# Two attention layers on one core: the transposes of the stacks, the scan of x and the scale of layer 1 change their place

### What is the reference?

```python
B, N, C, CK = 8, 64 * 64, 64, 8
# layer 0, for each image of the batch, xf is [N, C]
f = xf @ wf + bf; g = xf @ wg + bg; hh = xf @ wh + bh        # [N, CK], [N, CK], [N, C]
s = einsum('bnk,bmk->bnm', g, f)                             # [N, N]
x1 = gamma0 * einsum('bnm,bmc->bnc', softmax(s), hh) + x
# layer 1
q = x1 @ Wq + bq; k = x1 @ Wk + bk; v = x1 @ Wv + bv         # all [N, C]
energy = einsum('bic,bjc->bij', q, k)
out = gamma1 * einsum('bmn,bnc->bmc', softmax(energy), v) + x1
```

### What does the change do?

The 8 units of an image are worked on in the turn from layer 1 to layer 0, two images ahead, instead of in the first chunk: four of them after three of the last seven products of layer 1, four after the rest, before `turn_back`. Their copies out of PSUM move from VectorE to ScalarE. At the start of the kernel both first images' units come before the first search for maxima. The scan of x (two reductions instead of four) and the scale are worked out by VectorE in the turn as well; the scale takes one matmul in place of two, with coefficients worked out once at the start, and four chained operations in place of six. The work that makes f and g into high and low parts is spread over steps 1 to 4 of layer 1 (of 16), where all of it was in step 1.

```diff
-            def stack(image):
+            def stack(image, after_units=True):
...
                     pool.wait_ge(ready, image + 1)
+                    if after_units and half == 0:
+                        pool.wait_ge(unit_ps, image * UNITS)
...
-            def bound_of_mid(image, bank):
+            def bound_of_qk(image, bank):
 
                 pe.wait_ge(x_abs_ready, image + 1)
-                nc.tensor.matmul(bank[0:C, SQ:SQ + 1], mid_abs[:, :], x_abs[:, :], start=True, stop=True).then_inc(mid_ps, 1)
-
-            def bound_of_qk(image, bank):
-
-                pe.wait_ge(bound_sent, image + 1)
-                nc.tensor.matmul(bank[:, BANK - P:BANK], bound_in[:, :].to_broadcast([C1, P]), wb_abs[:, :],
-                                 start=True, stop=True).then_inc(bound_ps, 1)
+                nc.tensor.matmul(bank[:, 0:1], x_abs[:, :].to_broadcast([P, P]), x_coef[:, :], start=True, stop=True
+                                 ).then_inc(bound_ps, 1)
...
-            def turn_unit(image, n, step):
-
-                if n == 0:
-                    pe.wait_ge(f_stacked, (image + 1) * 4)
-                    pe.wait_ge(g_stacked, (image + 1) * 4)
-                pe.wait_ge(exp0_done, step - 1 + 1 + FREE_ST)
-                turn_stack(n, score_banks[:, 2 * ((step + 1) % 2), :])
...
-                    if i > 0 and unit_of(q, i - 1) is not None:
-                        pe.wait_ge(unit_sb, (image + 1) * UNITS + unit_of(q, i - 1) + 1)
...
-                    if unit is not None:
-                        turn_unit(image + 1, unit, step)
...
+            nc.tensor.transpose(sum_banks[0:C, 0, 0:P], mid_abs[:, :], ident[:, :]).then_inc(coef_ps, 1)
+            pe.wait_ge(coef_sb, 1)
+            nc.tensor.matmul(sum_banks[:, 1, 0:P], mid_t[:, :], wb_abs[0:C, :], start=True, stop=True)
+            nc.tensor.matmul(sum_banks[:, 0, 0:P], bound_in[:, :].to_broadcast([C1, P]), wb_abs[:, :],
+                             start=True, stop=True).then_inc(coef_ps, 1)
+            pe.wait_ge(coef_sb, 2)
...
+                bound_of_qk(image, score_banks[:, 0, :])
+                pe.wait_ge(w1s_ready, image + 1)
+            for image in range(2):
+                pe.wait_ge(f_stacked, (image + 1) * 4)
+                pe.wait_ge(g_stacked, (image + 1) * 4)
+                for n in range(UNITS):
+                    if image * UNITS + n >= 4:
+                        pe.wait_ge(unit_sb, image * UNITS + n - 3)
+                    turn_stack(n, score_banks[:, n % 4, :])
+            pe.wait_ge(unit_sb, 2 * UNITS)
...
-                for u in range(U1 - LAG1, U1):
+                for u in range(U1 - LAG1, NCH):
                     values1(image, T // 2 - 1, u)
+                pe.wait_ge(f_stacked, (ahead + 1) * 4)
+                pe.wait_ge(g_stacked, (ahead + 1) * 4)
+                for n in range(4):
+                    pe.wait_ge(exp1_done, 2 * (image + 1) * STEPS1 - (2 if n < 2 else 0) + FREE_S1)
+                    turn_stack(n, score_banks[:, n, :])
+                pe.wait_ge(unit_sb, ahead * UNITS + 1)
+                bound_of_qk(ahead, score_banks[:, 0, :])
+                for u in range(NCH, U1):
+                    values1(image, T // 2 - 1, u)
+                pe.wait_ge(w1s_ready, ahead + 1)
+                for n in range(4, UNITS):
+                    pe.wait_ge(unit_sb, ahead * UNITS + n - 3)
+                    turn_stack(n, score_banks[:, n - 4, :])
                 turn_back(image)
...
+            def turned_unit(image, n, bank, par):
+                act.wait_ge(unit_ps, image * UNITS + n + 1)
+                dst = f_tr if n % 2 == 0 else g_tr
+                nc.scalar.copy(dst[:, par, (n // 2) * CH:(n // 2 + 1) * CH], bank.bitcast(F16)).then_inc(unit_sb, 1)
...
+                for n in range(4):
+                    turned_unit(ahead, n, score_banks[:, n, :], par)
                 act.wait_ge(pv1_done, (image + 1) * STEPS1 + FREE_E1)
                 for j in range(0, NCH, 2):
                     nc.scalar.copy(o_tr[:, j, :], sum_banks[:, j, :]).then_inc(o_act, 1)
+                for n in range(4, UNITS):
+                    turned_unit(ahead, n, score_banks[:, n - 4, :], par)
...
+            dve.wait_ge(coef_ps, 2)
+            chain.count(nc.vector.reduce_max(x_coef[:, :], sum_banks[:, 1, 0:P], AX_X))
+            chain.link(nc.vector.reduce_max(b_coef_raw[:, :], sum_banks[:, 0, 0:P], AX_X))
+            nc.vector.tensor_scalar(b_coef[:, :], b_coef_raw[:, :], 2.0 ** -100, None, ALU.max).then_inc(coef_sb, 1)
...
+            def scan_x(image):
+                dve.wait_ge(xt_dve[0], (image + 1) * RT)
+                for j in range(SCANS):
+                    cols = slice(j * (N // 2 // SCANS), (j + 1) * (N // 2 // SCANS))
+                    chain.link(nc.vector.tensor_reduce(x_abs2[:, j:j + 1], x_tr[0][:, cols], AX_X, ALU.max,
+                                                       apply_absolute_value=True))
+                nc.vector.reduce_max(x_abs[:, :], x_abs2[:, :], AX_X).then_inc(x_abs_ready, 1)
+
+            def scales(image, par, bank):
                 dve.wait_ge(bound_ps, image + 1)
-                nc.vector.reduce_max(bound_top[:, :], bank[:, BANK - P:BANK], AX_X).then_inc(bound_read, 1)
-
-            def qk_power(image):
-                dve.wait_ge(bound_read, image + 1)
-                chain.link(nc.vector.tensor_scalar(bound[:, :], bound_top[:, :], 2.0 ** -100, None, ALU.max))
+                chain.link(nc.vector.tensor_tensor(bound[:, :], bank[:, 0:1], b_coef[:, :], ALU.add))
                 chain.link(nc.vector.tensor_scalar(pow2[:, :].bitcast(I32), bound[:, :].bitcast(I32), EXPONENT_BITS,
                                                    None, ALU.bitwise_and))
                 chain.link(nc.vector.reciprocal(inv_pow2[:, :], pow2[:, :]))
-
-            def scales(par):
                 chain.link(nc.vector.tensor_scalar(up[:, :], inv_pow2[:, :], 2.0 ** HALF_TOP, None, ALU.mult))
-                chain.link(nc.vector.tensor_scalar(down1[:, :], pow2[:, :], 2.0 ** -HALF_TOP, None, ALU.mult))
-                chain.link(nc.vector.tensor_tensor(down[:, par:par + 1], down1[:, :], down1[:, :], ALU.mult))
-                nc.vector.tensor_scalar(neg_down[:, par:par + 1], down[:, par:par + 1], -1.0, None, ALU.mult)
-                chain.count(nc.vector.tensor_tensor(b1s[:, par:par + 1], b1[:, :], up[:, :], ALU.mult))
+                nc.vector.scalar_tensor_tensor(down[:, par:par + 1], pow2[:, :], 2.0 ** (-2 * HALF_TOP), pow2[:, :],
+                                               ALU.mult, ALU.mult)
+                nc.vector.scalar_tensor_tensor(neg_down[:, par:par + 1], pow2[:, :], -2.0 ** (-2 * HALF_TOP), pow2[:, :],
+                                               ALU.mult, ALU.mult)
+                nc.vector.tensor_tensor(b1s[:, par:par + 1], b1[:, :], up[:, :], ALU.mult)
                 nc.vector.tensor_scalar(w1s[:, par, :], w1[:, :], up[:, 0:1], None, ALU.mult).then_inc(w1s_ready, 1)
...
-                    if unit_of(q, i) is not None:
-                        turned_unit(image + 1, unit_of(q, i), score_banks[:, 2 * ((i + 1) % 2), :], 1 - par)
-                    if q > 1 and i == TURN_AT:
-                        dve.wait_ge(turned0, image * NCH + q)
-                    if q == 2 and i == TURN_AT:
-                        mid_bound(image + 1, score_banks[:, 1, :])
-                    if q == 3 and i == TURN_AT:
-                        qk_bound(image + 1, score_banks[:, 1, :])
...
-                    if q == 3 and i == TURN_AT + 1:
-                        qk_power(image + 1)
-                    if q == 1 and i in range(SCAN_AT, SCAN_AT + 3 * RT, 3):
-                        scan_x(image + 1, (i - SCAN_AT) // 3)
-                    if q == 1 and i == SCAN_AT + 10:
-                        join_scans()
-                    if q == 3 and i == SCAN_AT:
-                        scales(1 - par)
...
             for image in range(2):
                 for r in range(RT):
                     turned_x(image, 0, r, score_banks[:, r, :])
+                scan_x(image)
+                fg_bias(image, image)
                 if image == 0:
-                    for j in range(RT):
-                        scan_x(0, j)
-                    join_scans()
-                    fg_bias(0, 0)
-                    mid_bound(0, pair_d[:, 1, :])
-                    qk_bound(0, pair_d[:, 1, :])
-                    qk_power(0)
-                    scales(0)
-            pieces(0, 0)
-            fg_bias(1, 1)
-            for n in range(UNITS):
-                turned_unit(0, n, sum_banks[:, n % 4, :], 0)
-            pieces(1, 1)
-            assert chain.n == 2 * LINK_PIECES + LINK_BOUND
-            rebase(START + 2 * LINK_PIECES + LINK_BOUND)
+                    fg_largest(0, 0)
+                scales(image, image, score_banks[:, 0, :])
+            for image in range(2):
+                if image == 1:
+                    fg_largest(1, 1)
```

(100 more changed lines are left out.)

23 lines of the change are left out of this document (2 added, 21 removed).

### Where does the old version spend its time?

The page is one execution under the profiler, slowest core; times in us unless marked ns, Lnnn a source line. Parts: engine busy times, 40 slices in busy tenths (PEclk is TensorE's granted clock), DMA queues, the critical chain, the costliest instruction groups (busy, mean ns, idle before and its releaser), DMA issues.

```text
span 4293.3 us, 84333 instructions
## 1 busy us (share of the span) xinstructions
PE 4051.4 (94%) x25628; PEld 1346.7 (31%) x25628; DVE 3335.8 (78%) x6400; ACT 3116.0 (73%) x5594; POOL 1953.2 (45%) x909
## 2 busy tenths in 40 slices
PE   5998999999999999999999999999999999999999
PEld 2223332233322333223332233323332233322333
DVE  6777877778777787778877788777887778877787
ACT  0566986679766797668966689666895668956688
POOL 3795008940189202981039710596106951079500
PEclk6899999999999999999999999999999999999999
DMA  0001000000000000000000000001000010000100
GB/s 32 1 1 31 1 11 1 11 21 1 11 1 11 21 1 11 1 13 18 1 11 1 19 12 1 11 1 31 1 1 12 1 31 1 1 11 1 31 1 11
DMA packets 15055, 41.83 MB, mean 10 GB/s; under 512 B 4068, under 2 KB 4068, under 8 KB 12260
## 3 DMA queue, kind: packets, MB, share of 16 engines
q1 hardware_dynamic: 14692, 36.96, 2.8%
HBM read 20.17 MB, written 8.39 MB: 7 GB/s over the span
## 4 chain that ended last, share of the span: by engine, by line
PE 79%; DVE 9%; issue 7%; ACT 2%; DVEq 0%; SPq 0%; POOL 0%; DMA 0%; ACTq 0%; POOLq 0%
PE sum_banks L494 20%; PE sum_banks L600 20%; PE score_banks L588 20%; PE score_banks L480 11%; PE sum_banks L516 3%; DVE tile_max L924 3%; PE sum_banks L452 2%; DVE o_tr L1107 2%; ACT e_whole L813 1%; DVE c_stack L967 1%; ACT g_tr L739 1%; DVE g_tr L919 1%; DVE k_low L987 0%; DVE x_mid L1150 0%; DVE f_tr L919 0%
## 5 line engine op out<-in xcount | busy, mean ns | idle before, releaser
L813 ACT ACTIVATE e_whole<-score_banks,exp_bias,down 128x512 f32<-128x512 f32 x2048 | 1573.6, 773 | 243.1 <-DVE o_tr L1107 200.3
L356 POOL TENSOR_TENSOR e_sum<-e_sum,e_whole 128x1024 f32<-128x1024 f32 x704 | 1658.9, 2356 | 176.0 <-ACT e_whole L757 131.7
L757 ACT ACTIVATE e_whole<-score_banks,no_bias,down 128x1024 f32<-128x1024 f32 x1024 | 1229.4, 1204 | 666.0 <-PE score_banks L480 633.1
L924 DVE TENSOR_REDUCE tile_max<-sum_banks 128x1 f32<-128x512 f32 (+1 forms) x2128 | 1362.7, 686 | 446.3 <-PE sum_banks L452 439.9
L1107 DVE TENSOR_SCALAR_CACHE_REDUCE o_tr<-score_banks,neg_down 128x1024 f32<-128x1024 f32 x1024 | 1313.1, 1283 | 308.5 <-PE score_banks L588 265.7
L494 PE MATMUL sum_banks<-e_whole,proj 128*64 128x512 f32 x4096 | 1143.2, 636 | 0.0
L600 PE MATMUL sum_banks<-e_whole,v_scaled 128*64 128x512 f32 x4096 | 1058.9, 598 | 51.1 <-DVE v_scaled L1097 19.9
L588 PE MATMUL score_banks<-k_high,q_split 128*64 128x512 f16 x4096 | 802.8, 384 | 42.9 <-ACT e_whole L813 22.0
L588 PE MATMUL score_banks<-k_low,q_split 128*64 128x512 f16 x4096 | 793.4, 379 | 0.0
L353 POOL TENSOR_TENSOR e_sum<-e_whole 128x1024 f32<-128x1024 f32 x32 | 75.4, 2357 | 1538.6 <-ACT e_whole L757 1538.6
L452 PE MATMUL sum_banks<-f_tr,g_tr 33*128 33x512 f16 x2128 | 709.5, 404 | 49.4 <-DVE tile_max L924 45.9
(11 more groups left out here) (154 smaller groups left out, 1721.4 us busy)
## 6 DMA issues: line engine op xcount, KB each, us to landing
x_in<-in_x_dram SPq DMA_DIRECT2D x19, 1024.0 KB, 4.9
out_dram<-x_mid SPq DMA_DIRECT2D x32, 256.0 KB, 2.7
k_high<-k_high SPq DMA_DIRECT2D x32, 128.0 KB, 2.2
k_low<-k_low SPq DMA_DIRECT2D x32, 128.0 KB, 2.2
w<-in_L_conv_wg_dram SPq DMA_DIRECT2D x2, 2.0 KB
w<-in_L_conv_wf_dram SPq DMA_DIRECT2D x2, 2.0 KB
w<-in_L_conv_wh_dram SPq DMA_DIRECT2D x2, 16.0 KB
b<-in_L_conv_bh_dram SPq DMA_DIRECT2D x1, 32.0 KB
```

Of the source, the lines that this page charges most:

```text
L356: nc.gpsimd.tensor_tensor(acc, acc, e_whole[:, i % U0, :], ALU.add).then_inc(e_added, 1)
L757: nc.scalar.activation(e_whole[:, i % U0, :].rearrange("p (a n) -> p a n", a=2), score_banks[:, 2 * (i % 2):2 * (i % 2) + 2, :], ACT.Exp, ...
L813: nc.scalar.activation(e_whole[:, u, h * BANK:(h + 1) * BANK], score_banks[:, 2 * (u % 2) + h, :], ACT.Exp, bias=exp_bias[:, u:u + 1], sca ...
L924: nc.vector.reduce_max(tile_max[:, blk, j:j + 1], sum_banks[:, (2 + j % banks) % 4, :], AX_X).then_inc(a_used, 1)
```

### How fast was the old version?

| what | before |
|---|---|
| TensorE busy | 4051.4 us, 94% |
| VectorE busy | 3335.8 us, 78% |
| ScalarE busy | 3116.0 us, 73% |
| GpSimd busy | 1953.2 us, 45% |
| chain that ended last, by engine | PE 79%, DVE 9%, issue 7%, ACT 2% |
| third image, chunk 1 of layer 0, 1158 to 1226 us | TensorE busy 64.33 of 68 us, granted clock 0.90 |
| chunk 2, 1226 to 1285 us | TensorE busy 57.78 of 59 us, clock 0.97 |
| chunk 3, 1285 to 1343 us | TensorE busy 57.77 of 58 us, clock 1.00 |
| chunk 4, 1343 to 1402 us | TensorE busy 56.73 of 59 us, clock 0.97 |
| start of layer 1, 1402 to 1450 us | TensorE busy 42.33 of 48 us, clock 1.00 |
| rest of layer 1, 1450 to 1662 us | TensorE busy 205.75 of 212 us, clock 1.00 |
| a step of chunk 1 without a unit: first scores of two steps | 1178.07 and 1179.69 us |
| turn of the third image: last scores' start of layer 1, first scores of the fourth image | 1665.7 and 1678.85 us |
| copy out of PSUM of one unit, 128x1024 | 0.69 us on VectorE |
| ScalarE's copy of 1024 columns to f16 (line 739) | 1.00 us |

### Did it help?

New time over old: 0.9838, so faster.

The changed kernel takes 4228.23 us (median of 4 runs, 4226.73 to 4230.22) against 4298.23 us for the kernel before (4 runs): a ratio of 0.9838, 95% interval 0.9821 to 0.9856. That is faster by 70 us, where 30 us were forecast. The span of the profiled execution went from 4293.3 to 4226.4 us.

The account below looks back on a forecast made before the run. TensorE, busy 94% of the span, was taken to bound the kernel almost everywhere. The terms -49 - 24 - 8 + 24 + 27 = -30 us gave 4270 us, range 4238 to 4300.

Parts of the forecast that it names:

- Units out of chunk 1: First chunk of layer 0: a step with a unit takes 2.38 us against 1.62 without; eight units, eight images, -49 us.
- Scan and scale out of chunks 2 and 4: Layer 0, second and fourth chunk: TensorE idles 1.22 and 2.27 us, third 0.23; -3 us an image, -24 us.
- Pieces of f and g spread: Layer 1: spreading the pieces saves some 1 us of an image's waits, -8 us.
- Turn: Layer 1's last scores to next image's first: 64 transposes and VectorE's scan add 3 us each turn, +24 us.
- Start: Kernel start: search for maxima begins at about 89 us instead of 59.60, once, +27 us after 3 us held up today.
- The strongest way to be slower that was named: Turn costs 9 us an image through ScalarE's last four copies and low clock: +18 us, 4318 us; slower overall given 0.10.

### Why the prediction missed

The direction was right, the size was not: 30 us were forecast, 70 measured. The main cause of the gain beyond the forecast, and the largest part of the whole, is that the scan of x and the scale of layer 1 left layer 0. With them alone moved the kernel took 4252.6 us instead of 4300.6, with the units (the transposes of the stacks) alone moved 4293.1. Within that, two products of one element a partition account for most: written with one tensor input instead of two and left where they were, they took the kernel to 4251.2 us and chunk 4 from 77.20 to 71.95 us an image, all that the change gains there. With both inputs in SBUF they wait for the end of the GpSimd addition that runs, 1.02 and 2.21 us instead of 0.15; TensorE then waits for the row maxima, and its clock falls.

Step by step:

- **Units out of chunk 1, forecast -49 us.** Right: chunk 1 fell by 54.5 us. The forecast took the difference of two steps, 0.76 us for each of 64 units; measured 0.85. The step without a unit had been taken right behind one with a unit, at 1.62 us; in the changed kernel it takes 1.55, and 2.38 less 1.55 is 0.83. TensorE's mean clock over chunk 1 stayed as low as before, 0.89 against 0.90 in the third image, 0.89 against 0.92 over the eight.
- **Scan and scale out of chunks 2 and 4, forecast -24 us.** This is the term that failed: it measured -70.5 us (28.3 + 42.2). It was sized by TensorE's idle time in windows, 1.22 and 2.27 us against 0.23. Two things were lost so. A matmul at half clock counts as busy, and after the stall of chunk 4 TensorE ran 4 us at 0.57 of full clock with no idle time at all. And the windows had bounds rounded to a microsecond; by the first scores of each chunk, chunk 2 took 59.9 us and chunk 3 56.7, a difference of 3.2 us that stood in the trace. The two long products could be read there too, 2.21 us beside neighbours of 0.15. In chunk 2 the scan's own lengthening of two steps is about 1 us of 3.5; the rest is the split's 2.0 us wait for GpSimd and the clock. The two were not separated by a run.
- **Pieces of f and g spread, forecast -8 us.** Layer 1 became 13.7 us longer in sum instead. The spreading itself did about what was forecast; what the forecast lacked is a price of the units' move in layer 1. Layer 1's steps 9 to 40 took 63.7 us an image in the kernel before, 65.6 with the units alone moved, 65.6 again in the changed kernel with the pieces put back into one step, and 64.5 in the changed kernel. So the units' move costs 1.9 us an image there (+15 us) and the spreading gives back 1.1 (-9 us). The traces show where, though no run isolates it: GpSimd's stacking started some 2 us later, and behind it the 4.6 us addition of the bias made VectorE's weights wait 2.4 to 3.4 us in each image, where they had waited 0.6 to 1.45. Spread, the stacking meets the weights in steps 33 to 40 instead: these take 19.4 us instead of 14.8, steps 9 to 24 only 30.2 instead of 34.1. The other 0.9 us an image (+7.5 us) is in the first eight steps of layer 1, which take 22.6 us in some images and 23.3 to 24.6 in others, in the kernel before too. TensorE's granted clock tells the two kinds apart: each longer image has a stretch at the low clock in or just ahead of these steps, and none of the others has; from 2428.4 to 2432.4 us in the fifth image of the changed kernel the clock is 0.57. Why it falls there in some images and not in others is open.
- **Turn, forecast +24 us.** Measured +11.7 us, 1.7 us a turn where 3 were forecast: the first four units filled TensorE's wait for the last weights (1.04 us), and the wait that the scan adds ahead of the weights runs at the same time as they do; the second four took 1.8 us, but the wait of 0.68 us ahead of the transposes of the result is gone. The scan and scale alone cost the turn 2.0 us and the units alone 1.5, together 1.7.
- **Start, forecast +27 us.** The size was right, +28.4 us, partly by luck: the search for maxima began at 93.45 us where 89 was forecast, and from there to the first scores the kernel took 5.5 us less than before, where the forecast allowed for 3.

With the failed term as measured the sum of the forecast would have been -76.5 us. From there the units (-5.5), the turn (-12.3), layer 1 (+21.7), chunk 3 (+2.6) and the start and end (+3.1) lead to the -66.9 us of the profiled spans.

The strongest way to be slower that was named, a turn dearer by 9 us because ScalarE's last copies hold up the scores and the clock stays low for longer, did not come: the last copy ends at 1164.5 us in the second image's turn, ahead of the scores at 1165.8, and though the mean clock of chunk 1 was a little lower (0.89 instead of 0.92), the chunk was 6.8 us shorter.

### What carries over to other kernels?

Where GpSimd adds up beside a busy VectorE, look for tiny VectorE operations with durations far above their neighbours', and compare their end with that of the GpSimd instruction that runs: a change of form (a per-partition scalar in place of a second tensor) can be worth more than moving the work. Size a stretch by its length from first matmul to first matmul against a clean sister stretch, not by TensorE's idle time, because what a fallen clock costs is booked as busy. And a wait or a moved operation on GpSimd shifts which VectorE operation pays for its longest instruction, so short GpSimd instructions bound the longest wait: cut into four, the addition of the bias made no wait of the weights longer than 1.17 us, though layer 1 gained only 0.5 us an image by it.

### What did the runs show of the hardware?

- VectorE's scalar products with one element a partition did not wait for GpSimd (0.14 to 0.21 us beside a running addition), while those of 4, 8 and 128 elements did: up to 1.01, 2.10 and 0.66 us.
- After GpSimd's reduction across partitions its next tensor instruction started late: 7.44 us after it in the third image of the kernel before, with the data ready 5 us earlier. With a semaphore wait ahead of the stacking the pause came behind that wait, 7.5 us from the high part to the first stack although the reduction had ended 31 us before; without it the stacking started 0.1 us behind the high part. So the wait, which is met long before, was not free of effect, but here its removal cost 31 us.
- ScalarE's copy of a 128x1024 unit took 1.01 to 1.10 us, VectorE's 0.69 us.
